# Three additions to a softmax denominator's running sum, moved from VectorE to GpSimd

### What is the reference?

```python
q = rmsnorm((hidden_states @ Wq).reshape(B, Sq, H, D), gq)        # H = 16, D = 128
k = rmsnorm((encoder_hidden_states @ Wk).reshape(B, Skv, H, D), gk)
scores = jnp.einsum('bqhd,bkhd->bhqk', q, k) * scale
attn = jax.nn.softmax(scores, axis=-1)                            # over 1601 rows
out = jnp.einsum('bhqk,bkhd->bqhd', attn, v)
```

### What was edited?

The last three additions to `run_sum` of the first part (tiles 5, 6 and 7 of the last batch) are taken out of VectorE's program. GpSimd makes them behind its last all-reduce, each with a wait for the tile's exponential and for the addition before it. They count on the same semaphore, so `rescale_sums` waits as before.

```diff
@@ dve_program
             subtract_max(second - 1)
             numerator_lo(second - 2)
-            track_sum(second - 3)
-            track_sum(second - 2)
             subtract_max(second)
             numerator_lo(second - 1)
             subtract_max(second + 1)
...
             subtract_max(second + 3)
-            track_sum(second - 1)
             numerator_lo(second + 2)
             rescale_sums()
@@ pool_program
             pool.partition_all_reduce(fq_raw[:], run_max[:], P, bass.bass_isa.ReduceOp.max).then_inc(max_spread, 1)
+            for u in range(LAST + PART - 3, LAST + PART):
+                pool.wait_ge(exped, u + 1)
+                pool.wait_ge(summed, sum_count(u - 1))
+                pool.tensor_tensor(run_sum[:], run_sum[:], ring[:, u % RING], ALU.add).then_inc(summed, 1)
```

### What does the profiler show before the change?

One profiled execution on the slowest core, in us unless ns is written; L12 is line 12 of the kernel. 1 busy time (PEld: TensorE's weight loads), 2 busy tenths in 40 slices (PEclk: granted clock), 3 DMA queues, 4 the chain that ended last, 5 costly groups with the idle time before them and its releaser, 6 DMA issues.

```text
span 1450.7 us, 22229 instructions
## 1 busy us (share of the span) xinstructions
PE 1434.2 (99%) x6829; PEld 1179.5 (81%) x6829; DVE 1241.0 (86%) x1997; ACT 996.7 (69%) x3689; POOL 165.2 (11%) x119
## 2 busy tenths in 40 slices
PE   9999999999999999999999999999999999999998
PEld 7778888888888888888888888888887877887887
DVE  8746888999999999999999998988899999777543
ACT  5676777776777777677777777777776667647432
POOL 2210000002000200020011002000200210123342
PEclk9999999999999999999999999999999999999999
DMA  6542332222222232213322331212211143641000
GB/s 203 178 135 84 103 91 69 86 84 70 84 88 73 70 102 88 70 59 88 96 74 68 96 101 44 78 58 62 62 59 48 46 140 110 217 174 60 1 0 29
DMA packets 105622, 125.15 MB, mean 86 GB/s; under 512 B 10913, under 2 KB 80289, under 8 KB 104353
## 3 DMA queue, kind: packets, MB, share of 16 engines
q1 hardware_dynamic: 98208, 116.40, 26.0%
q10 hardware_dynamic: 7296, 7.34, 1.5%
HBM read 101.59 MB, written 22.12 MB: 85 GB/s over the span
## 4 chain that ended last, share of the span: by engine, by line
PE 81%; DVE 13%; issue 3%; ACT 2%; DMA 0%; POOL 0%; DVEq 0%; ACTq 0%; POOLq 0%
PE ps L36 25%; PE ps L38 25%; PE ps L37 24%; DVE ring L1261 3%; DVE p_lo L42 2%; PE ps L991 2%; PE ps L992 2%; DVE ring L1229 1%; PE ps L1009 1%; PE ps L1010 1%; ACT ps L1877 1%; PE ps L864 1%; DVE q_rstd L1141 0%; DVE k_sum L1186 0%; DVE q_n L1096 0%
## 5 line engine op out<-in xcount | busy, mean ns | idle before, releaser
L1877 ACT ACTIVATE ps<-ps 128x128 f32<-128x128 f32 x1212 | 316.4, 261 | 119.0 <-PE ps L38 117.3
L36 PE MATMUL ps<-wk_hi,cT_hi 128*128 128x512 f32 x808 | 315.8, 391 | 1.4 <-ACT sq L1871 0.5
L38 PE MATMUL ps<-wk_hi,cT_lo 128*128 128x512 f32 x808 | 314.4, 389 | 0.0
L37 PE MATMUL ps<-wk_lo,cT_hi 128*128 128x512 f32 x808 | 314.4, 389 | 0.0
L1877 ACT ACTIVATION_READ_ACCUMULATOR ps<-ps 128x1 f32 x1212 | 224.2, 185 | 0.0
L36 PEld LDWEIGHTS ps<-wk_hi,cT_hi 128*128 128x128 f32 x808 | 151.7, 188 | 37.1 <-issue 3.4
L38 PEld LDWEIGHTS ps<-wk_hi,cT_lo 128*128 128x128 f32 x808 | 151.7, 188 | 31.7
L37 PEld LDWEIGHTS ps<-wk_lo,cT_hi 128*128 128x128 f32 x808 | 151.7, 188 | 31.0
L36 PE MATMUL ps<-fq_hi,cT_hi 128*128 128x512 f32 x416 | 161.8, 389 | 0.0
L37 PE MATMUL ps<-fq_lo,cT_hi 128*128 128x512 f32 x416 | 161.8, 389 | 0.0
L38 PE MATMUL ps<-fq_hi,cT_lo 128*128 128x512 f32 x416 | 161.8, 389 | 0.0
(11 more groups left out here) (245 smaller groups left out, 2659.1 us busy)
## 6 DMA issues: line engine op xcount, KB each, us to landing
cT_raw<-in_ctxT SPq DMA_DIRECT2D x96, 128.0 KB, 2.8
cn_raw<-in_ctx SPq DMA_DIRECT2D x96, 128.0 KB, 2.3
row_raw<-in_wgu SPq DMA_DIRECT2D x32, 256.0 KB, 2.8
w_raw<-in_wguT SPq DMA_DIRECT2D x32, 256.0 KB, 2.7
qk_scratch<-folded ACTq DMA_DIRECT2D x8, 896.0 KB, 4.4
fq_raw<-qk_scratch SPq DMA_DIRECT2D x14, 512.0 KB, 3.9
pc_scratch<-pc_out SPq DMA_DIRECT2D x7, 1024.0 KB, 4.2
pc_raw<-pc_scratch SPq DMA_DIRECT2D x8, 896.0 KB, 8.2
```

The lines of the kernel that those rows point to most:

```text
L36: pe.matmul(dst, l_hi, r_hi, start=first, stop=False)
L37: pe.matmul(dst, l_hi, r_lo, start=False, stop=False)
L38: return pe.matmul(dst, l_lo, r_hi, start=False, stop=last)
L1877: done = act.activation(head, head, ACT.Square, accum_out=k_sum[:, i, g * GH + h:g * GH + h + 1])
```

### What were the times without the change?

| | before |
|---|---|
| median of 3 runs | 1453.0 us |
| the profiled execution's span | 1450.7 us |
| TensorE (PE) busy | 1434.2 us, 99% |
| VectorE (DVE) busy | 1241.0 us, 86% |
| ScalarE (ACT) busy | 996.7 us, 69% |
| GpSimd (POOL) busy | 165.2 us, 11% |
| chain that ended last, by engine | PE 81%, DVE 13%, issue 3%, ACT 2% |
| additions to `run_sum` (L1295), 128x1024 | 83, mean 1220 ns |

### Did it help?

Change in run time: +0.27%.

The changed kernel takes 1456.55 us (median of 11 runs, 1455.88 to 1457.27), the kernel before 1452.81 us in the same runs: 3.74 us more, a ratio of 1.0027 with a 95% interval of 1.0019 to 1.0035. The profiled executions have spans of 1454.7 and 1450.7 us. Up to the last all-reduce the two run alike; the changed kernel's trace is 0.16 us later there.

What follows compares the result with a forecast made beforehand. VectorE was taken to set the pace where the change acts. Full blocking by GpSimd's additions, 7.5 us, less 3.7 us removed gave 3.8 us more, partial blocking 1 to 3; a near complete block gave 1456.5 us, range 1450.8 to 1458.2.

Steps and rivals of the forecast that it cites:

- The main cause: Last batch, end of first part: GpSimd's additions hold VectorE up nearly completely, 7.5 us against 3.7 us of work removed.
- The way to a time that isn't slower: GpSimd's additions, unlike its reductions, run beside VectorE's operations without holding them up: 2.5 us gained, 1450.5 us.
- The 2.5 us that free additions were expected to gain: Of VectorE's 3.7 us of removed work, about 2.5 us lie ahead of TensorE's start at 1198.17 us.
- wait of 0.41 us that was counted on: Last batch, end of first part: TensorE's next products wait 0.41 us for a low part that VectorE writes.
- The loss to an addition: Each 128x1024 addition on GpSimd holds VectorE up for its whole length, estimated at about 2.5 us.
- The step on when they begin: Additions become ready at 1189.1 us, when the reduction ends, in the middle of VectorE's busiest chain.
- Nothing behind it can absorb much: Behind VectorE's delayed chain little of the loss can be absorbed, since TensorE runs on without slack.
- the sum of the prediction, 3.8 us: Three GpSimd additions holding VectorE up for their whole length, 7.5 us, less 3.7 us taken off VectorE: 3.8 us more.

### Why was the prediction right, and where its steps were not?

**The main cause held.** Additions on GpSimd were expected to keep VectorE from its own work for longer than VectorE needs to make them. Three operations of VectorE were lengthened by 2.20, 2.18 and 2.15 us while GpSimd added, 6.53 us, and 3.59 us of additions were gone. With the additions left out altogether the kernel took 1449.2 us, so on GpSimd they cost 7.35 us, on VectorE 3.5 us. With fills in their place, which write for 9.22 us and read nothing, it took 1449.29 us and no operation of VectorE was longer. So it is GpSimd's reading beside VectorE's that costs, as far as these runs tell the two apart, and not its work as such; no run let GpSimd read without adding.

**The way to a time that isn't slower didn't happen.** It was that additions, unlike reductions, might run beside VectorE. They do beside an operation that reads one on-chip tile and the accumulators: `rescale_context` took its 1.22 us beside an addition. They don't beside operations that read two on-chip tiles, which most of this stretch are. The Trainium skill (its DVE is VectorE, its SBUF the on-chip memory) says this on its page "SBUF — State Buffer", section "Who interferes with whom": "A DVE instruction with two SBUF inputs contends with a GpSimd instruction that reads SBUF, not with one that only writes it". The traces agree: 3.4 us beside additions, 1.22 us beside fills. The trace of the kernel before already spoke against this way: in the feed-forward part nine casts of VectorE, 128x512 with one input, each start beside an addition of GpSimd and last 1.54 us, and the same cast without one lasts 0.42 us. The 2.5 us that free additions were expected to gain were too few as well: with the additions left out the kernel gained 3.5 us. Besides the wait of 0.41 us that was counted on, TensorE's waits of 1.72 us ahead of it and 0.71 us behind it were gone.

**The loss to an addition was set too high.** Each was taken to cost VectorE its whole length, estimated at 2.5 us from twice 128x512. The length was right, GpSimd's own record of a single one is 2.45 us, but VectorE lost 2.2 us to each. VectorE's net loss was 2.9 us, not 3.8.

**The step on when they begin failed.** They were taken to start at 1189.1 us, when the reduction ends, and to fill VectorE's chain ahead of TensorE's restart. They started at 1198.87 us. Until then VectorE ran 2.5 us ahead and TensorE's two waits of 2.13 us vanished, and then all three losses fell together, into one wait of 5.00 us.

**A term was missing.** After that wait TensorE's matmuls ran 0.427 us apart instead of 0.227, at a granted clock of 0.54 on the mean, most of it at the lower of its two levels, 1.2 GHz: 1.7 us. With TensorE kept busy through most of the gap they ran 0.23 us apart at a granted clock of 1.00 and the kernel took 1455.59 us, 0.96 us less.

**"Nothing behind it can absorb much" was wrong by 0.7 us.** TensorE's wait of 0.71 us at the start of the next stage vanished, since behind the slow matmuls TensorE came later, measured against the engines that prepare its operands: in the kernel before ScalarE takes up the last batch's denominators 0.89 us behind the product of TensorE that completes them (1214.77 against 1213.88 us), in the changed kernel 0.08 us behind it (1218.59 against 1218.51 us). So 5.00 - 2.13 = 2.87 us of waits, plus 1.7 us, less about 0.7 us, make some 3.9 us; measured were 3.74. That the sum of the prediction, 3.8 us, and its forecast of 1456.5 us, 3.5 us more, come so close is in part luck: a loss 0.9 us too large, a missing term of 1.7 us and a missing relief of 0.7 us nearly cancel.

### What carries over to other kernels?

Before work goes to an idle GpSimd, look at what VectorE reads beside it: each addition there held up the VectorE operations with two on-chip inputs that came up while it ran, here by 2.2 us to save 1.2 us. One on-chip input alone is no safeguard, as the nine casts of 1.54 us instead of 0.42 us show. Such work fits beside VectorE operations that read accumulators, as when a single addition passed half hidden and the kernel kept its time (1452.98 against 1452.7 us). And count a gap of TensorE by more than its length: 5.0 us of waiting brought 1.7 us of slow matmuls.

### What did the runs show that was not expected?

GpSimd's first addition begins 9.6 us behind its all-reduce, though everything it waits for is there 0.85 us behind it at the latest (the last exponential ends at 1190.10 us). Fills in the same place begin after 0.12 us. With one addition instead of three the delay is 9.98 us, but there the addition also waits for VectorE's second one, which ends at 1192.68 us, so that 6.6 us stay unexplained. VectorE's order stands 2.4 us later in that run and the addition begins only 0.44 us later, so it isn't a certain place in that order that lets GpSimd in. With the next stage's loads held back the delay is 7.1 us; with TensorE's gap filled and the loads unchanged it is 9.0 us. What GpSimd does in the meantime wasn't found. The Trainium skill's page "GPSIMD Engine Reference", section "Instruction dispatch", puts about 6 us, with no instruction in the profile, on the first call of freshly loaded code. The delays here, 6.6 to 9.6 us, are longer; no run here shows whether that is part of them.
